# A gated cross-attention and expert layer: two stages as one program, with four PSUM banks for each

## The chip, the core and the metric

The kernel runs on one core of a Trainium2 chip. The metric is the device time of one execution in microseconds. The engines of a core are TensorE (PE, with its weight loads PEld), VectorE (DVE), ScalarE (ACT), GpSimdE (POOL) and SyncE (SP), which here only issues DMAs. Each engine works through its own queue in order and meets the others at semaphores.

## The reference

64 batches of 128 tokens with 256 features pass through cross-attention (16 heads of 16) and a mixture of 16 experts, in which each group of 8 batches gives 64 tokens per batch to each expert.

```python
x = x + tanh(g_xattn[0]) * attention(layernorm(x), ctx, ctx)   # rope on q and k, softmax, Wo
h = layernorm(x)
probs = softmax((silu(h @ router_w1) @ router_w2).T, axis=-1)  # per batch: 16 experts x 128 tokens
weights, tokens = top_k(probs, 64)                             # weights normalised to sum 1
gate = silu(h[tokens] @ w1)                                    # per expert, F = 512
out = (gate * (h[tokens] @ w2)) @ w3
x = x + tanh(g_ffn[0]) * scatter_add(tokens, out * weights)
```

## The kernel before

Every fp32 matmul is done in three passes of fp16 high and low halves (`three_pass`, L42), so each operand is split once by a ScalarE copy (the high half, `high`) and a VectorE or GpSimdE subtraction (the low half).

**Stage one, `attention_phase`.** A software pipeline over t = -5 to 67. Iteration t does the scores, the softmax and the weighing of V for batch t, the projections for batches ahead of it (x is turned for t + 3, v is projected for t + 2), and for batches behind it the output projection (t - 2) and the router (t - 3, t - 4). The scores come in four chunks of four heads. A chunk passes from TensorE's `scores` (S_ps, L517) to VectorE's `minima` (L817), ScalarE's `exps` (L686), TensorE's `turn_p` (PT_ps, L526), ScalarE's `p_high` (L663), VectorE's `p_low` (L823) and TensorE's `weigh_v` (small_ps). S_ps and PT_ps have two banks each. Routing of a group (logits turned, softmax, eight rounds of max and replace, places) is laid over the eight iterations from t = 12 + 8g. H, POS, WT and AUX keep the tokens and the routing of all groups in SBUF.

**Stage two, `expert_phase`.** 128 units, one for each group and expert; four units of one group make a quad. A unit has four f-iterations. In each of them TensorE does six gate matmuls (`up`, G_ps), six value matmuls (V_ps), twelve down matmuls of the unit before (`down`, Y_ps), and gathers a sixteenth of the next quad's tokens with a one-hot matrix (`gather`, X_ps, L1130, from `pick`). ScalarE does Silu from G_ps (L1229), VectorE the product with V_ps (L1303), ScalarE and GpSimdE split it (L1200, L1345). VectorE weighs the rows of Y_ps (L1275), and GpSimdE adds them to the output with an indirect DMA (`add_rows`, L1335). G_ps, V_ps and Y_ps have two banks each, X_ps and sel_ps one. At the end of each unit `select` (L1171) fetches weights and row numbers of the slots into sel_ps, and VectorE's `slots_of` reads them: two sums (L1285) and a cast to slot_row (L1290). `picks` (L1263) makes a quarter of the next quad's one-hot matrix at f = 0.

The 512 KB of each of a unit's three weight matrices come from DRAM in fp32 for each unit anew (SP, L1117) and are split by ScalarE (L1200) and VectorE (L1250), 384 times in all.

Of the kernel before, what the change touches and what calls it, by code (L numbers as in the profile page):

```python
# [5 lines left out]
F32 = mybir.dt.float32  # L6
F16 = mybir.dt.float16
# [18 lines left out]
SEL = 6  # L26
HI, LO = 0, 1
# [19 lines left out]
def attention_phase(nc, io, keep, dims):  # L47

    NB, D, E, RH = dims["NB"], dims["D"], dims["E"], dims["RH"]
    K = D // P
    ctx = ExitStack()
    with ctx:
# [8 lines left out]


        ident = sb("ident", [P, P])  # L70
        ident16 = keep["ident16"]
        rope = sb("rope", [P, 2, 2, HD])
        w_raw = sb("w_raw", [P, 4, K, D])
        WT4 = sb("WT4", [P, 4, 2, K, D], F16)
        rw1_raw = sb("rw1_raw", [P, K, RH])
# [4 lines left out]
        bvo = sb("bvo", [P, 2, D])  # L80
# [4 lines left out]
        bvT = sb("bvT", [P, 2, K, P], F16)  # L85
        bias = sb("bias", [P, D])
        bias_hi = sb("bias_hi", [P, D], F16)
        bias_lo = sb("bias_lo", [P, D], F16)
        bias_row0 = sb("bias_row0", [P, D], F16)
# [7 lines left out]


# [13 lines left out]
        qkr = sb("qkr", [P, 2 * D])  # L112
# [4 lines left out]
        V = sb("V", [P, 2, 2, HEADS, HD + 1], F16)  # L117
# [14 lines left out]
        L = sb("L", [P, NB, E])  # L132


        Lg = sb("Lg", [P, P])
# [18 lines left out]
        S_ps = [bank("S0_ps"), bank("S1_ps")]  # L154
        PT_ps = [bank("PT0_ps"), bank("PT1_ps")]
        qk_bank = bank("qk_bank")
        small = bank("small_ps")
        vo_bank = bank("vo_bank")
        T_ps = bank("T_ps")
        att_ps = small[:, 0:HEADS * (HD + 1)].rearrange("p (h d) -> p h d", d=HD + 1)  # L160
        r1_ps = T_ps[:, 0:P]
        r2_ps = T_ps[:, P:P + E]
        v_ps = vo_bank[:, 0:D]
        o_ps = vo_bank[:, D:2 * D]
# [5 lines left out]
        s_ident16_set = sem("ident16_set")  # L170
# [68 lines left out]
        s_tk_copy = sem("tk_copy")  # L239
# [19 lines left out]
        s_aux_held = sem("aux_held")  # L259
        SMALL_IN = 16 * 11  # L260

        FIRST, ROUTED = -5, GB + 4
        NG = NB // GB
        ROUNDS = TOP // 8
        assert GB == 8 and ROUNDS == 8 and NG > 1

        def slots(eng, step):  # L270

            parts = ["softmax", "probabilities"] + ["rounds"] * 4 + ["weights", "places"]
            for t in range(FIRST, NB + 4):
                g, k = (t - ROUTED) // GB, (t - ROUTED) % GB
                if t < ROUTED:
                    step(t, t % 2)
                else:
                    step(t, t % 2, parts[k], g, 2 * (k - 2))

        def has(n):  # L280
            return not isinstance(n, int) or 0 <= n < NB
# [4 lines left out]

        block = ctx.enter_context(nc.Block())

        @block.sync
        def _(sp):  # L290
            sp.dma_start(ident[:, :], io["ident"]).then_inc(s_ident_in, 16)
# [13 lines left out]
            sp.dma_start(keep["iota"][:, :], io["iota"]).then_inc(s_small_in, 16)  # L305
            sp.dma_start(rows_in[:, :, :], io["rows"].rearrange("p (n c) -> p n c", c=3)).then_inc(s_small_in, 16)

            def step(t, par):
                if has(t + 4):
                    n = t + 4  # L310
                    need(sp, s_xT_ps, n - 1)
                    need(sp, s_c_in_done, 16 * n)
                    sp.dma_start(c_in[:, par, :], io["ctx"][n]).then_inc(s_c_in_done, 16)
                if has(t - 3):
                    n = t - 3
                    sp.wait_ge(s_h_lo, n + 1)
                    need(sp, s_r1, n)
                    need(sp, s_hT_in, 16 * n)
                    sp.dma_start_transpose(hT[:, :, :, :].rearrange("p a k q -> p (a k) q"),
                                           keep["H"][:, n, :, :].rearrange("p a d -> p (a d)")  # L320
                                           ).then_inc(s_hT_in, 16)
                if has(t - 1):
                    n = t - 1
                    need(sp, s_x1_done, n - 1)
                    need(sp, s_xr_in, 16 * n)
                    sp.dma_start(x_res[:, 1 - par, :], io["x"][n]).then_inc(s_xr_in, 16)
                if has(t - 2):
                    n = t - 2
                    need(sp, s_x1_out, 16 * n)
                    sp.wait_ge(s_x1_done, n + 1)  # L330
                    sp.dma_start(io["out"][n], x1[:, par, :]).then_inc(s_x1_out, 16)
                if has(t - 1):
                    n = t - 1
# [6 lines left out]
                if has(t + 6):  # L340
                    n = t + 6
                    need(sp, s_xn_ready, n - 1)
                    sp.wait_ge(s_x_in_done, 16 * n)
                    sp.dma_start(x_in[:, par, :], io["x"][n]).then_inc(s_x_in_done, 16)
                if has(t + 2):
                    n = t + 2
# [4 lines left out]
                    sp.dma_start_transpose(QT[:, par, :, :], QS[:, :, :, :].rearrange("p h s d -> p (h s d)")  # L351
                                           ).then_inc(s_qT_in, 16)
                    sp.dma_start_transpose(KT[:, par, :, :], KS[:, :, :, :].rearrange("p h s d -> p (h s d)")
                                           ).then_inc(s_kT_in, 16)

            for t in range(FIRST, NB + 4):
                step(t, t % 2)
# [3 lines left out]
        def _(pool):  # L361
# [12 lines left out]
            for g in range(NG):  # L374
                cells = keep["AUX"][:, g, :, :, :].rearrange("p u b c -> p u b c")[:, :, :, 3:6]
                pool.tensor_copy(cells, rows_in[:, GB * g:GB * (g + 1), :].unsqueeze(1).broadcast_to(
                    [P, E, GB, 3]))

            def split_weights(g):

                cells = keep["AUX"][:, g, :, :, :]
                w = keep["WT"][:, g, :, :]
                left = [w_left[:, k, :].rearrange("p (u b) -> p u b", b=GB) for k in range(2)]
                pool.wait_ge(s_tk_keep, g + 1)
# [11 lines left out]

            def rstd(t):

                cols = slice(0 if has(t + 5) else 1, 2 if has(t - 2) else 1)
# [15 lines left out]
            def by_head(a):  # L415
                return a.rearrange("p (c h j) -> p c h j", c=2, j=HD)

            def halves(a):
                return a.rearrange("p (c h t j) -> p c h t j", c=2, t=2, j=HD // 2)

            def step(t, par, part=None, g=None, r=None):
                if has(t - 3):
                    n = t - 3
                    pool.wait_ge(s_h_sb, n + 1)
                    pool.tensor_copy(keep["H"][:, n, HI, :], h32[:, :]).then_inc(s_h_hi, 1)
                    pool.wait_ge(s_h_hi, n + 1)
                    pool.tensor_tensor(keep["H"][:, n, LO, :], h32[:, :], keep["H"][:, n, HI, :],
                                       ALU.subtract).then_inc(s_h_lo, 1)
                if has(t + 2):
                    n = t + 2  # L430
                    pool.wait_ge(s_qk_sb, n + 1)
                    need(pool, s_rot, n)
                    pool.tensor_tensor(
                        by_head(rot_a[:, :]), by_head(qk[:, :]),
                        rope[:, 0, :, :].unsqueeze(2).broadcast_to([P, 2, HEADS, HD]), ALU.mult)
                if has(t - 4):
                    n = t - 4
                    pool.wait_ge(s_r_act, n + 1)
                    need(pool, s_r2, n)
                    pool.tensor_tensor(aT[:, HI, :], r_a[:, :], zeros[:, :], ALU.add).then_inc(s_a_hi, 1)  # L440
                if has(t + 2):
                    n = t + 2
                    for half in range(2):
                        a = pool.tensor_tensor(
                            halves(rot_b[:, :])[:, :, :, half, :], halves(qk[:, :])[:, :, :, 1 - half, :],
                            rope[:, 1, :, half * 8:half * 8 + 8].unsqueeze(2).broadcast_to([P, 2, HEADS, 8]),
                            ALU.mult)
                    a.then_inc(s_rot_sin, 1)
                if has(t - 4):
                    n = t - 4  # L450
                    pool.wait_ge(s_a_hi, n + 1)
                    pool.tensor_tensor(aT[:, LO, :], r_a[:, :], aT[:, HI, :],
                                       ALU.subtract).then_inc(s_a_lo, 1)
                if has(t + 2):
                    n = t + 2
                    pool.wait_ge(s_rot_sin, n + 1)
                    need(pool, s_qk_hi, n)
                    need(pool, s_qk_lo, n)
                    pool.tensor_tensor(qkr[:, :], rot_a[:, :], rot_b[:, :], ALU.add).then_inc(s_rot, 1)
                if has(t - 1):  # L460
                    n = t - 1
                    pool.wait_ge(s_att_hi, n + 1)
                    need(pool, s_attT_in, 16 * n)
# [962 lines left out]
```

## Time and profile before

| | |
|---|---|
| time, median of 3 | 2942.45 us (2940.49 to 2945.43) |
| the profiled execution | 2947.7 us, of which 2945.9 us are the span |
| attention, to the first gate matmul | 811.7 us |
| TensorE busy over the span | 94% |
| VectorE, ScalarE, GpSimdE busy | 64%, 62%, 68% |
| DMA | 358 MB, 122 GB/s |

Times within a profile are microseconds from the span's start. A timeline's row gives the start of a merged run of instructions, its length, the engine, the line, what it writes and reads, and how often; in square brackets stands the idle time of the engine ahead of it and what ended that. Matmuls are pipelined: a run's length holds the way through the array of its last matmul, so the next run starts before the length is over. The clock is that which TensorE was granted, with 1.00 for 2.4 GHz and 0.50 for 1.2 GHz.

### The profile page before, as it was taken

What the parts mean: (1) busy time and instruction counts of PE and PEld (TensorE: products, weight loads), DVE (VectorE), ACT (ScalarE), POOL (GpSimd) and SP (SyncE); (2) the same over time, 40 slices, a digit from 0 to 9 for tenths busy, and PEclk for the clock granted to TensorE, in tenths of its full rate; (3) what the DMA queues carried; (4) which work ended last, traced back from release to release, by engine and by line L of the source; (5) the groups of instructions that cost most, each with busy time, mean ns of one, the idle gap of its engine ahead of it and who ended that gap; (6) DMA issues with size and microseconds to landing.
All of it is one profiled execution on the core that took longest, in us unless ns stands there. A gap on an engine that the chain in (4) does not pass through costs nothing.

```text
span 2945.9 us, 63178 instructions
## 1 busy us (share of the span) xinstructions
PE 2767.9 (94%) x21424; PEld 1813.0 (62%) x21424; DVE 1893.2 (64%) x3589; ACT 1820.5 (62%) x3756; POOL 2010.6 (68%) x1994
## 2 busy tenths in 40 slices
PE   5888888888599999999999999999999999999998
PEld 4766666666356666666666666666666666666665
DVE  4888898888655555555555555555555555555554
ACT  4888888888465555555555555555555555555553
POOL 5888778877356666666666666666666666666666
PEclk8999999988699999999999999999999999999999
DMA  3655565554356565555556555555556555565554
GB/s 88 127 121 119 112 120 116 117 112 105 72 123 131 125 131 126 126 132 125 132 120 132 125 131 126 126 132 125 132 120 132 126 131 126 126 132 125 132 126 79
DMA packets 455869, 358.41 MB, mean 122 GB/s; under 512 B 224128, under 2 KB 390016, under 8 KB 455552
## 3 DMA queue, kind: packets, MB, share of 16 engines
q1 hardware_dynamic: 381824, 287.23, 36.1%
q0 software_dynamic: 73728, 67.14, 20.1%
q8 instruction: 176, 2.88, 0.4%
q14 instruction: 141, 1.16, 0.1%
HBM read 228.43 MB, written 75.50 MB: 103 GB/s over the span
## 4 chain that ended last, share of the span: by engine, by line
PE 72%; ACT 0%; POOL 0%; DVE 0%; issue 0%; POOLq 0%
PE Y_ps L42 23%; PE G_ps L42 23%; PE V_ps L42 23%; PE X_ps L1130 4%; PE sel_ps L1171 0%; ACT X L1200 0%; POOL out_dram L1335 0%; ACT W L1200 0%; POOL U L1345 0%; DVE Y L1275 0%; DVE pick L1263 0%; POOLq L1334 0%
## 5 line engine op out<-in xcount | busy, mean ns | idle before, releaser
L1345 POOL TENSOR_TENSOR U<-u,U 128x512 f16<-128x512 f32 x512 | 643.1, 1256 | 641.5 <-ACT U L1200 641.5
L1335 POOL DMA_INDIRECT out_dram<-Y,slot_row x512 | 805.1, 1573 | 85.2 <-issue 80.7
L1200 ACT ACTIVATE X<-X_ps 128x512 f16<-128x512 f32 x500 | 298.8, 598 | 820.0 <-PE X_ps L1130 820.0
L1250 DVE SCALAR_TENSOR_TENSOR W<-w_raw,W 128x1024 f16<-128x1024 f32 x384 | 470.5, 1225 | 491.0 <-ACT W L1200 491.0
L42 PE MATMUL Y_ps<-W,U 128*128 128x256 f16 x6144 | 754.0, 273 | 1.8 <-POOL U L1345 1.8
L42 PE MATMUL G_ps<-X,W 128*128 128x512 f16 x3072 | 747.5, 379 | 2.2 <-ACT X L1200 2.2
L42 PE MATMUL V_ps<-X,W 128*128 128x512 f16 x3072 | 746.9, 379 | 0.0
L42 PEld LDWEIGHTS Y_ps<-W,U 128*128 128x128 f16 x6144 | 601.0, 98 | 173.3 <-issue 2.0
L42 PEld LDWEIGHTS V_ps<-X,W 128*128 128x128 f16 x3072 | 300.8, 98 | 363.0 <-issue 1.0
L42 PEld LDWEIGHTS G_ps<-X,W 128*128 128x128 f16 x3072 | 290.6, 98 | 254.2 <-ACT X L1200 2.7
L1303 DVE SCALAR_TENSOR_TENSOR u<-V_ps,sg 128x512 f32<-128x512 f32 x512 | 351.1, 686 | 144.1 <-PE V_ps L42 142.0
L1275 DVE TENSOR_SCALAR Y<-Y_ps,slots 128x256 f32<-128x256 f32 x512 | 247.7, 484 | 263.8 <-PE Y_ps L42 262.4
L1200 ACT ACTIVATE W<-w_raw 128x1024 f16<-128x1024 f32 x384 | 402.3, 1048 | 0.0
L1229 ACT ACTIVATE sg<-G_ps 128x512 f32<-128x512 f32 x512 | 302.4, 591 | 102.4 <-PE G_ps L42 102.3
L686 ACT ACTIVATE Pr<-S_ps,mn 128x128 f32<-128x128 f32 x1024 | 291.8, 370 | 62.6 <-DVE mn L817 58.1
L1200 ACT ACTIVATE U<-u 128x512 f16<-128x512 f32 x512 | 320.9, 627 | 4.5 <-DVE u L1303 3.6
L1130 PE MATMUL X_ps<-pick,H 128*128 128x256 f16 x1000 | 191.4, 273 | 6.0 <-DVE pick L1263 4.9
L817 DVE TENSOR_REDUCE mn<-S_ps 128x4 f32<-128x512 f32 x256 | 173.4, 677 | 14.9 <-PE S_ps L517 14.8
L823 DVE TENSOR_TENSOR PT<-PT_ps,PT 128x512 f16<-128x512 f32 x256 | 170.5, 666 | 7.0 <-ACT PT L663 3.4
L526 PE MATMUL PT_ps<-ident,Pr 128*128 128x128 f32 x1024 | 172.8, 296 | 1.0 <-ACT Pr L686 1.0
L42 PE MATMUL small_ps<-V,PT 128*128 128x17 f16 x3072 | 118.5, 172 | 48.8 <-DVE PT L823 47.5
L663 ACT ACTIVATE PT<-PT_ps 128x512 f16<-128x512 f32 x256 | 155.6, 608 | 11.8 <-PE PT_ps L526 11.7
(138 smaller groups left out, 2709.5 us busy)
## 6 DMA issues: line engine op xcount, KB each, us to landing
w_raw<-in_w_dram SPq DMA_DIRECT2D x384, 512.0 KB, 3.6
x_in<-in_x_dram SPq DMA_DIRECT2D x64, 128.0 KB, 2.2
c_in<-in_ctx_dram SPq DMA_DIRECT2D x64, 128.0 KB, 2.6
x_res<-in_x_dram SPq DMA_DIRECT2D x64, 128.0 KB, 2.3
out_dram<-x SPq DMA_DIRECT2D x64, 128.0 KB, 2.0
out_dram<-Y,slot_row POOLq DMA_INDIRECT x512, 3.8
QT<-QS SPq DMA_TRANSPOSE x64, 3.3
KT<-KS SPq DMA_TRANSPOSE x64, 3.2
```

The costliest lines, as they stand in the source:

```text
L42: mm = eng.matmul(out, stationary(a, k), moving(b, k), start=(first and n == 0), stop=(last and n == len(todo) - 1), skip_group_check=True)
L526: mm = pe.transpose(PT_ps[c % 2][:, h * P:(h + 1) * P], Pr[:, c % 2, h, :], ident[:, :])
L686: a = act.activation(Pr[:, c % 2, h, :], S_ps[c % 2][:, h * P:(h + 1) * P], ACT.Exp, bias=mn[:, c % 2, h:h + 1], scale=-1.0)
L817: dve.tensor_reduce(mn[:, c % 2, :], S_ps[c % 2][:, :].rearrange("p (h k) -> p h k", h=4), AX_X, ALU.min).then_inc(s_min_done, 1)
L1130: mm = pe.matmul(dst[:, 256 * k:256 * (k + 1)], keep["H"][:, GB * group_of(q) + b, part, k * P:(k + 1) * P], pick[:, par, b // 2, :, b % 2 ...
L1200: return act.activation(out, in_, ACT.Copy, scale=scale)
L1229: act.activation(sg[:, f % 2, :], G_ps[f % 2][:, :], ACT.Silu, scale=1.0 / W_UP).then_inc(s_silu_done, 1)
L1250: return dve.scalar_tensor_tensor(out=out, in0=in_, scalar=scale, in1=hi, op0=ALU.mult, op1=ALU.subtract)
L1275: dve.tensor_scalar(Y[:, t, :], Y_ps[t % 2][:, 0:D], slots[:, i % 2, t, 0:1], None, ALU.mult).then_inc(s_y_sb, 1)
L1303: dve.scalar_tensor_tensor(out=u32[:, f % 2, :], in0=V_ps[f % 2][:, :], scalar=1.0 / W_UP, in1=sg[:, f % 2, :], op0=ALU.mult, op1=ALU.mult ...
L1335: pool.indirect_dma_start(out=out_rows, out_offset=bass.IndirectOffsetOnAxis(ap=slot_row[:, i % 2, t:t + 1], axis=0), in_=Y[:, t, :], in_o ...
L1345: pool.tensor_tensor(U[:, i % 2, LO, f, :], u32[:, f % 2, :], U[:, i % 2, HI, f, :], ALU.subtract).then_inc(s_u_lo, 1)
```

## The change

Both stages become one function. Iterations t = -5 to 15 run as before, with the routing of group 0 drawn into t = 12 to 15. Then come the 128 units, and iteration t = 16 + u // 2 of attention is spread over the eight f-iterations (s = 0 to 7) of units u and u + 1. The units from 104 on have no attention beside them. In the merged part each stage has four PSUM banks: one for the scores, one for P turned, one for weighing V, and one (M_ps) for all other attention matmuls in turn; one each for G, V, X, and one for Y and the selection together. Silu becomes Tanh on ScalarE and a product on VectorE (`gate`). The selection of unit u - 1 is made behind the first gate matmuls of unit u. Weights are split for the first 16 units alone; the halves are written to DRAM and loaded again in fp16 for each later unit. H is a ring of 24 batches.

```diff
+        banks = [bank(f"bank{b}") for b in range(8)]
+        small, M_ps = banks[2], banks[3]
+        vo_bank, T_ps = banks[6], banks[7]
+        G_ps, V_ps, Y_ps, X_ps = banks[4:8]
+        sel = Y_ps[:, D:D + TILES * 2 * SEL].rearrange("p (t b c) -> p t b c", t=TILES, b=2)
+        def S_bank(n, c):
+            return banks[0] if n >= START or c % 2 == 0 else banks[4]
...
+            def next_weights(m, u):
+
+                if u < E:
+                    keep_split(m, u)
+                    if u + 1 < E:
+                        load(m, u + 1)
+                elif u < UNITS:
+                    reload(m, u)
...
+            for u in range(UNITS):
+                for f in range(FC):
+                    t, s = START + u // 2, 4 * (u % 2) + f
+                    if (u, f) > (0, 0):
+                        u_low(*previous(u, f))
+                    if previous(u, f)[0] >= 1:
+                        add_rows(previous(u, f)[0] - 1, previous(u, f)[1])
...
+                    if s == 2:
+                        rotate_cos(t + 2)
+                    if s == 3:
+                        rotate_sin(t + 2)
+                    if s == 4:
+                        rotate_sum(t + 2)
...
+            def up_gate(u, f):
+                if f == 0:
+                    if u % QE == 0:
+                        pe.wait_ge(s_x_sb, 4 * (u + 4))
+                    split_ready(pe, 0, u)
+                need(pe, s_gate_done, 4 * u + f)
...
+            for u in range(UNITS):
+                q, i, t = u // QE, u % QE, START + u // 2
+                for f in range(FC):
+                    s = 4 * (u % 2) + f
+                    g, k = routed(t)
+                    up_gate(u, f)
+                    if f == 0 and u:
+                        select(u - 1)
+                    if s == 1:
+                        scores(t, 1)
+                    if s == 3:
+                        scores(t, 2)
+                    if s == 5:
+                        scores(t, 3)
+                    if s == 7:
+                        scores(t + 1, 0)
+
+                    up_value(u, f)
+                    if s == 0:
+                        turn_x(t + 3)
...
+                    if s == 2:
+                        weigh_v(t - 1, 3)
+                        project_out(t - 2)
+                    if s == 3:
+                        project_qk(t + 3)
+                    if s == 4:
+                        weigh_v(t, 0)
+                        route_2(t - 4)
+                    if s == 5:
+                        route_1(t - 3)
+                    if s == 6:
+                        weigh_v(t, 1)
+                        project_v(t + 2)
...
+                    if u:
+                        down(u - 1, f)
+                    if s == 0:
+                        weigh_v(t - 1, 2)
+                        turn_p(t - 1, 3)
+                    if s == 2:
+                        turn_p(t, 0)
+                    if s == 4:
+                        turn_p(t, 1)
+                    if s == 6:
+                        turn_p(t, 2)
...
+            def gate(u, f):
+                dve.wait_ge(s_th_done, 4 * u + f + 1)
+                dve.scalar_tensor_tensor(out=sg[:, f % 2, :], in0=sg[:, f % 2, :], scalar=1.0, in1=G_ps[:, :],
+                                         op0=ALU.add, op1=ALU.mult).then_inc(s_gate_done, 1)
...
+                    if previous(u, f)[0] >= 1:
+                        weighted(previous(u, f)[0] - 1, previous(u, f)[1])
+                    if f == 0 and u:
+                        slots_of(u - 1)
+                    if f == 0 and q + 1 < NQ:
+                        picks(q + 1, i)
+                    if s == 0:
+                        p_low(t - 1, 2)
+                        route_gate(t - 4)
+                    if s == 1:
+                        x_low(t + 3)
+                        x_stats(t + 5)
+                    if s == 2:
+                        p_low(t - 1, 3)
+                        x_moments(t + 5)
+                    if s == 3:
+                        add_att(t - 2)
+                        divide(t - 1)
+                        att_out(t - 1)
+                    if s == 4:
+                        bias_qk(t + 3)
+                        p_low(t, 0)
+                        h_stats(t - 2)
...
+                    gate(u, f)
...
+                    gated(u, f)
+                    if f == 0 and u < E:
+                        weights(2, u)
+                    if f in (1, 2) and u + 1 < E:
+                        weights(f - 1, u + 1)
```

## Rows read from the trace of the kernel before

**Rows 1.** Windows: length, busy by engine, granted clock, DMA share, GB/s.

```profile
811.70:2932.70 2121.00, 2119.23 (x13789) 1311.72 (x13790) 1222.16 (x1912) 1192.54 (x1903) 1406.58 (x1022) 1.00 0.58 127
216.00:745.80 529.80, 448.53 (x5432) 349.54 (x5431) 472.25 (x1181) 438.44 (x1313) 423.23 (x674) 0.91 0.56 114
```

**Rows 2.** Timeline of TensorE over one expert unit.

```profile
1499.91 1.46 PE L42 MATMUL G_ps<-X,W 128*128 128x512 f16 x6
1501.20 1.46 PE L42 MATMUL V_ps<-X,W 128*128 128x512 f16 x6
1502.50 1.47 PE L42 MATMUL Y_ps<-W,U 128*128 128x256 f16 x12
1503.81 0.38 PE L1130 MATMUL X_ps<-pick,H 128*128 128x256 f16 x2
...
1516.48 1.46 PE L42 MATMUL G_ps<-X,W 128*128 128x512 f16 x6
```

**Rows 3.** Timeline of TensorE between the two stages.

```profile
795.58 0.48 PE L605 MATMUL qk_bank<-ident,t_pos 128*128 128x128 f32 x1 [9.88 <-DVE t_pos L908]
...
811.72 2.74 PE L42 MATMUL G_ps<-X,W 128*128 128x512 f16 x6 [2.22 <-ACT X L1200]
```

**Rows 4.** Timeline of TensorE over one attention iteration (t = 11).

```profile
161.66 0.46 PE L42 MATMUL small_ps<-V,PT 128*128 128x17 f16 x12
...
162.44 0.60 PE L526 MATMUL PT_ps<-ident,Pr 128*128 128x128 f32 x4
...
164.05 0.28 PE L576 MATMUL vo_bank<-bias_row,sixteen 32*128 32x256 f16 x1
...
164.93 0.60 PE L526 MATMUL PT_ps<-ident,Pr 128*128 128x128 f32 x4
...
165.79 1.49 PE L42 MATMUL qk_bank<-WT,xT 128*128 128x256 f16 x12
167.11 0.45 PE L42 MATMUL small_ps<-V,PT 128*128 128x17 f16 x12
167.41 0.22 PE L42 MATMUL T_ps<-rw,aT 128*128 128x16 f16 x3
...
168.87 0.49 PE L42 MATMUL T_ps<-hT,rw 128*128 128x128 f16 x6
170.25 0.83 PE L42 MATMUL vo_bank<-WT,xT 128*128 128x256 f16 x6 [0.89 <-DVE V L781]
170.92 0.60 PE L526 MATMUL PT_ps<-ident,Pr 128*128 128x128 f32 x4
```

**Rows 5.** Groups of the page: busy us, mean ns, idle before and its end.

```profile
L1303 DVE SCALAR_TENSOR_TENSOR u<-V_ps,sg 128x512 f32<-128x512 f32 x512 | 351.1, 686 | 144.1 <-PE V_ps L42 142.0
...
L1229 ACT ACTIVATE sg<-G_ps 128x512 f32<-128x512 f32 x512 | 302.4, 591 | 102.4 <-PE G_ps L42 102.3
```

**Rows 6.** Timeline of VectorE, two steps of 128x512 in a row.

```profile
257.09 0.69 DVE L823 TENSOR_TENSOR PT<-PT_ps,PT 128x512 f16<-128x512 f32 x1
257.70 0.68 DVE L976 SCALAR_TENSOR_TENSOR qk<-qk_bank,bqk 128x512 f32<-128x512 f32 x1
```

**Rows 7.** Timeline, VectorE's cast and GpSimdE, at two units' ends.

```profile
1007.82 1.84 DVE L1290 CAST slot_row<-slots 128x4 uint32<-128x4 f32 x1
1007.91 1.72 POOL L1345 TENSOR_TENSOR U<-u,U 128x512 f16<-128x512 f32 x1
...
1057.32 0.31 DVE L1290 CAST slot_row<-slots 128x4 uint32<-128x4 f32 x1
```

**Rows 8.** Timeline of GpSimdE, the sum of the rotation.

```profile
165.97 1.28 POOL L459 TENSOR_TENSOR qkr<-rot_a,rot_b 128x512 f32<-128x512 f32 x1
```

**Rows 9.** Timeline of TensorE around two falls of its clock.

```profile
435.20 0.33 PE L605 MATMUL qk_bank<-ident,t_pos 128*128 128x128 f32 x1 [1.44 <-DVE t_pos L908]
...
436.01 0.61 PE L517 MATMUL S_ps<-KT,QT 64*128 64x128 f16 x4
...
443.90 0.39 PE L517 MATMUL S_ps<-KT,QT 64*128 64x128 f16 x4
...
744.60 1.46 PE L42 MATMUL vo_bank<-WT,xT 128*128 128x256 f16 x6 [0.80 <-DVE V L781]
```

More of the change, by code:

```diff
@@ L26 @@
 SEL = 6
+RING = 24
+START = 16
+FIRST = -5
 HI, LO = 0, 1
@@ L259, in attention_phase @@
         s_aux_held = sem("aux_held")
-        SMALL_IN = 16 * 11
[L265 to L278, printed above, removed]
+        s_aux_rows = sem("aux_rows")
@@ L413, in rstd @@
                                        ALU.mult).then_inc(s_ln1_shift, 1)
[L415 to L463, printed above, removed]
-                    pool.tensor_tensor(att16[:, LO, :], att[:, :, :].rearrange("p h d -> p (h d)"),
-                                       att16[:, HI, :], ALU.subtract).then_inc(s_att_lo, 1)
-                if part == "places":
-                    split_weights(g)
-                if has(t + 5) or has(t - 2):
-                    rstd(t)
-                if has(t + 2):
-                    n = t + 2
@@ L482, in _ @@
+            u_low(UNITS - 1, FC - 1)
+            add_rows(UNITS - 2, FC - 1)
+            for t in range(TILES):
+                add_rows(UNITS - 1, t)
+            for t in range(TILES):
+                pool.wait_ge(s_added[t], 16 * UNITS)
         @block.tensor
@@ L655, in _, with gather @@
-            slots(pe, step)
-            turn_logits(NG - 1, NB + 4)
-            turn_routing(NG - 1, NB + 4)
+                if t < START:
+                    pe.wait_ge(s_qk_sb, t + 4)
+                else:
+                    m_free(t, "routing")
+                pe.transpose(M_ps[:, 0:P], t_pos[:, :], ident[:, :])
+                pe.transpose(M_ps[:, P:2 * P], t_wt[:, :], ident[:, :]).then_inc(s_tk_T2, 1)
+            def gather(q, j, dst=X_ps, spare=1):
+                b, half = j // 2, j % 2
+                n = GB * (q // QE) + b
+                pe.wait_ge(s_pick_set, 4 * q + b // 2 + 1)
+                need(pe, s_x_sb, 16 * q + j + 1 - spare)
+                for k in range(K):
+                    mm = pe.matmul(dst[:, 256 * k:256 * (k + 1)], H[:, n % RING, half, k * P:(k + 1) * P],
+                                   pick[:, q % 2, b // 2, :, b % 2, :], start=True, stop=True)
+                mm.then_inc(s_x_ps, 1)
@@ new lines, in down @@
+            def down(u, t):
+                if t == 0:
+                    split_ready(pe, 2, u)
+                    pe.wait_ge(s_sel_sb, u + 1)
+                need(pe, s_y_sb, 4 * u + t)
+                for k in range(FC):
+                    if t == 0:
+                        pe.wait_ge(s_u_hi, 4 * u + k + 1)
+                        pe.wait_ge(s_u_lo, 4 * u + k + 1)
+                    mm = three_pass(pe, Y_ps[:, 0:D], lambda a, k: U[:, u % 2, a, k, t * P:(t + 1) * P],
+                                    lambda b, k: W3[:, u % 2, b, k, :], [k], k == 0, k == FC - 1)
+                mm.then_inc(s_y_ps, 1)
@@ new lines, in select @@
+            def select(u):
+                if u % E == 0:
+                    pe.wait_ge(s_aux_rows, u // E + 1)
+                    pe.wait_ge(s_aux_col, 3 * (u // E + 1))
+                need(pe, s_y_sb, 4 * u)
+                need(pe, s_sel_sb, u)
+                for t in range(TILES):
+                    mm = pe.matmul(sel[:, t, :, :], pick[:, u // QE % 2, t, u % QE, :, :],
+                                   AUX[:, u // E % 2, u % E, 2 * t:2 * t + 2, :],
+                                   start=True, stop=True, skip_group_check=True)
+                mm.then_inc(s_sel_ps, 1)
@@ L660, in _ @@
+            select(UNITS - 1)
+            for f in range(TILES):
+                down(UNITS - 1, f)
         @block.scalar
@@ L778, in _ @@
+            u_high(UNITS - 1, FC - 1)
         @block.vector
@@ L990, in step @@
-                routing(3, part, g, r)
-                if has(t + 1):
-                    minima(t + 1, 0)
-                if has(t - 2):
-                    n = t - 2
-                    dve.wait_ge(s_ln_rstd, n + 8)
-                    need(dve, s_h_lo, n)
-                    norm_apply(h32[:, :], x1[:, par, :], 1).then_inc(s_h_sb, 1)
-            slots(dve, step)
-            for part in ("softmax", "probabilities"):
-                for at in range(4):
-                    routing(at, part, NG - 1, None)
@@ L1359, in flamingo_kernel @@
[L1359 to L1374 removed]
+                dve.wait_ge(s_sel_sb, u + 1)
@@ L1377 @@
+            weighted(UNITS - 2, FC - 1)
+            slots_of(UNITS - 1)
+            for f in range(TILES):
+                weighted(UNITS - 1, f)
 _INS = {
```

1479 lines of the change are left out of this document (800 added, 679 removed).

## The prediction

> **What bounds the kernel now.** I read the windows first, since a share over the whole span mixes two stages. In the expert stage TensorE is busy 2119.23 of 2121.00 us at a granted clock of 1.00 (the 2.4 GHz level): nothing but TensorE's own work sets its length. In the attention stage TensorE is busy 448.5 of 529.8 us at a mean clock of 0.91, with VectorE (472.3) and ScalarE (438.4) as loaded [rows 1]. 46 iterations (t = 16 to 61) lie in that window: 11.52 us each. So attention has holes that expert matmuls could fill, and the expert stage has VectorE, ScalarE and GpSimdE half idle. TensorE's own work is then the floor of any merged order, and I read it off the timeline of TensorE, from start to start, which leaves out the pipelined ends. An expert unit takes 16.57 us (1499.91 to 1516.48): per f 1.29 for the gate matmuls, 1.30 for value, 1.31 for down, the rest for the gather and, once a unit, the selection [rows 2]. No row of it shows a wait.
>
> **The change part by part.**
>
> *What goes.* Iterations t < 16 stay. From the start of t = 16 (216.0 us) to the first gate matmul (811.7 us) the kernel before spends 595.7 us [rows 1, 3]; this stretch is taken out.
>
> *What comes back: attention's matmuls*, at the full clock and back to back, from the timeline of one batch [rows 4]: one chunk's turn of P and scores 0.86 (164.93 to 165.79), weighing V 0.30 (167.11 to 167.41); four chunks 4.64. Turning x is 0.48 (161.66 to 162.44 less 0.30), the q and k projections 1.32, bias and output 0.88, v 0.67; the first router step about 0.34 (0.49 less a pipelined end of 0.15), the second 0.08 (0.22 likewise). Left to do at t = 16: 48 batches of chunks (222.7), 45 of x, q and k (81.0), 46 of v (30.8), 50 of output (44.0), 51 and 52 of the router (21.5), and seven routing turns of 0.4 (2.8): **403 us**.
>
> *The change-over.* Group 0's routing is drawn into t = 12 to 15 (some 6 us of VectorE in a stage that VectorE bounds; I take 4), one us is waited for its last product, then 16 gathers and evictions run alone. Before, 16.1 us lay between the last routing turn and the first gate matmul [rows 3], 5 of them at a block's end and 2 for weight splits on ScalarE, both gone here: 9 to 10 stay. Sum **15 us**, between 10 (routing hidden) and 22 (nothing saved).
>
> *Units.* 128 x 16.57 us stay as they are if the single banks keep up. In a bare f the gate matmuls end 1.46 us after their start; tanh takes what Silu took (0.59), the new VectorE product what the old one took (0.69) [rows 5]; with the hand-overs the bank is free at 2.85, and its next use is at 4.12. The value bank is read from 2.85 to 3.5 and wanted at 5.4; the Y bank is read from 4.1 to 4.6 and wanted at 6.7. Slack 1.2 us or more: no cost. If that cover goes, each 0.1 us of lateness costs 41 us over the 416 shared f. At the end, four down steps share one bank and pay three hand-overs of 0.7: **2 us**.
>
> *Weight splits.* 384 of them on ScalarE and VectorE become 48, and 80 of 128 units' worth would only have freed engines that TensorE does not wait for [rows 1]: nothing. The reloads have the same bytes (512 KB). On SP they wait for TensorE to leave a buffer, and the attention's loads and transposes queue behind them; the shortest of these ways, h to the router, has five f (over 20 us) between issue and use. Nothing, with 0 to 20 us as the bound for a late transpose.
>
> *A new wait.* I walked each engine's queue through the eight f of an iteration. One order fails. At the start of every unit VectorE reads the selection that TensorE makes **after** the gate matmuls of f = 0, and everything behind it on VectorE waits: the cast to slot_row, the picks, and, in the fifth f, bias_qk and then p_low(t, 0). TensorE's weigh_v(t, 0) stands in the same f right behind the value matmuls and needs that p_low. From the gate's start: selection done 1.55, sums 1.95, cast 2.0, picks 2.07, bias_qk 2.67, p_low 3.28 to 3.95 (a 128x512 step follows the one before after 0.61 [rows 6]), weigh_v at 4.09. TensorE could have begun it at 2.69. The wait is **1.40 us**, at least. Down, the next turn of P and the gather queue behind it.
>
> The cast can make it longer. It mostly takes 0.31 us, but 1.84 when a GpSimdE tensor operation starts beside it (1007.82 and 1007.91): it ends with that operation [rows 7]. In the fifth f GpSimdE does add_rows at 0.5 to 1.6 and then the sum of the rotation, 1.28 us long [rows 8], so the cast at 2.0 meets it and ends near 2.85. That gives **2.25 us**; 2.7 if add_rows holds GpSimdE longer. The Trainium skill (Advanced Engine Details and Errata, VectorE Performance Modes) says that VectorE's second SBUF port is shared with GpSimdE and that they block each other in two-port modes. The trace agrees (1.84 against 0.31); without that rule the time would be the first rival's. I take 2.25 because the nearest row shows the cast held.
>
> 48 iterations have such a chunk: 48 x 2.25 = **108 us** (67 to 130).
>
> *The clock.* After a gap of 1.44 us on TensorE a scores step took 0.61 instead of 0.39 us: the clock had gone to its lower level (1.2 GHz) [rows 9]. A gap of 0.89 us left it alone [rows 4]. Over the attention window the mean of 0.91 is 48 us lost in some twenty dips, 2.4 us each [rows 1] (the one at 744.60 is the last of them, a v step of 1.46 instead of 0.83 us [rows 4, 9]). A gap of 2.25 us can do that too; against it stands that the 43 us around it are dense, as attention's are not. I take a dip in 4 of 10: 48 x 0.4 x 2.4 = **46 us**, between 0 and 48 x 3.6 = 173 (the longest dips last some 7 us at half speed).
>
> *Sum.* 2945.9 - 595.7 + 15 + 403 + 2 = 2770 us, the floor; with 108 + 46 it is 2924 us of span. The profiled execution took 2947.7 us for its 2945.9 of span, and the median is 5.2 less than that, so I take 3.4 off the span: **2921 us**.
>
> **The rivals.**
>
> *The cast is not held* (GpSimdE comes later than I place it). Then the wait is 1.40 and too short for a dip: 2770 + 67 = 2837 of span, which is **2834 us**. For it: most casts before take 0.31 [rows 7].
>
> *The clock oscillates* (the slower side). Each gap brings a dip of the long kind: 2770 + 108 + 173 = 3051, **3048 us**. The change loses once gap and dip together cost 176 / 48 = 3.7 us in an iteration, so from 1.4 us of dip upwards. For it: the gap of 1.44 was followed by a long dip [rows 9]. Against it: expert matmuls fill the time on both sides. The Trainium skill (TensorE: Matmul & The Clock Gate, A second HAM failure mode: psum-queue depth-cycling) describes a kernel whose turns through PSUM banks left short idles and made the clock go up and down; halving the banks invites this. By the rule the time would be this rival's; the attention window's clock of 0.91 agrees that it happens in this kernel, the expert stage's 1.00 does not.
>
> *The single banks are late* where attention's pieces stand ahead of the gate product on VectorE. Half a us in two of eight f: 52 x 2 x 0.5 = 52 us more, **2973 us**. Against it: by my walk the closest f (the first of an iteration) has 0.6 to 1.1 us to spare.
>
> *The overlap does not happen*: some wait across the queues (a transpose behind a reload, say) makes attention cost in the merged loop what it cost alone, 11.5 us a batch instead of 8.4. That is 48 x 3.1 = 149 us on the floor of 2770, with the gap 3027 of span, **3024 us**. I give it little, since the queues that I walked have no such wait.
>
> **How the numbers follow.** Forecast 0.45 (2875 without a dip to 2990 with one of 2.4 us each), cast free 0.16, oscillating clock 0.20, late banks 0.12, no overlap 0.07. A measurement here can tell about 0.2% (6 us) from no change. The forecast's own spread puts 0.30 of its 0.45 below 2937, 0.07 within, 0.08 above; with the 0.16 of the free cast, and 0.03 and 0.01 of a merged loop without overlap: faster 0.49, same 0.08, slower 0.43. The sign is thus nearly open, and I say so: 176 us would be gained, and 3.7 us per iteration give them all back. The range for 8 in 10 is 2835 to 3045.
>
> **What would show it.** The first gate matmul at about 231 us; in the merged stretch a PE period of 33.1 + 8.4 + gap per iteration (45 us); one idle of about 2 us per iteration before weigh_v's small_ps, released by VectorE's PT; the cast slot_row at 0.3 or near 1 us; a clock of 0.95 to 0.99 in that stretch and 1.00 in the 24 last units, which still take 16.57 us each. Idle before G_ps released by sg, or before V_ps and Y_ps, would show the single banks wrong. Idle released by a DMA would show the SP queue wrong.

## The result and the profile after

| | before | after |
|---|---|---|
| time, median of 4 | 2943.53 us (2940.49 to 2945.43) | 3019.82 us (3019.46 to 3020.15) |
| ratio, 95% interval | | 1.0261 (1.0246 to 1.0276) |
| span of the profiled execution | 2945.9 us | 3018.2 us |
| first gate matmul | 811.72 us | 237.43 us |

The change makes the kernel 2.6% slower, where 0.8% faster was forecast. The time lies within the range that was given; the sign is wrong.

The page of the kernel after: its first line, the busy time of each engine with its share of the span, and the granted clock in 40 slices.

```profile
span 3018.2 us, 62658 instructions
...
PE 2790.7 (92%) x21424; PEld 1816.6 (60%) x21424; DVE 1861.9 (62%) x3757; ACT 1554.2 (51%) x3418; POOL 2050.3 (68%) x1994
...
PEclk7989999999999999999999999999999999999999
```

TensorE was busy 94% of a shorter span before, so the loss is idle time and slow matmuls on TensorE. The windows (length, busy time of each engine, granted clock, DMA share, GB/s) tell where:

```profile
600.00:2200.00 1600.00, 1487.83 (x11416) 968.73 (x11413) 960.35 (x1958) 801.90 (x1791) 1086.09 (x1051) 0.95 0.54 119
...
2400.00:2560.00 160.00, 158.45 (x1160) 100.04 (x1158) 90.43 (x185) 73.98 (x147) 109.47 (x99) 1.00 0.55 129
```

In the merged stretch 112 of 1600 us are idle and the clock is 0.95; near its end both are nearly whole. In [rows 1] the expert stage had no idle and 1.00, the attention stage 0.91. What TensorE waited for (total, times, longest; the arrow names the engine and line that ended the wait), over the whole span:

```profile
PE bank L45 <- DVE PT L1284: 157.4, 64, 3.7
PE bank L45 <- DVE xT L1310: 10.8, 3, 7.3
PE bank L45 <- DVE V L1235: 9.7, 12, 1.6
```

One wait is nearly all of it: VectorE's low half of P, before weighing V. The groups that answer to [rows 5] (busy us, mean ns, idle before):

```profile
L1460 DVE SCALAR_TENSOR_TENSOR sg<-sg,bank 128x512 f32<-128x512 f32 x512 | 351.0, 685 | 564.8 <-ACT sg L1154 563.3
...
L1154 ACT ACTIVATE sg<-bank 128x512 f32<-128x512 f32 x512 | 305.5, 597 | 341.6 <-PE bank L45 340.5
```

The tanh takes 0.60 us and the new product 0.69, what Silu and the old product took, and no wait of TensorE on a gate, value or Y bank is among those above. The timeline of one fifth f (t = 25), all engines, with the idle of an engine ahead of a row in brackets:

```profile
676.72 0.48 DVE L1443 TENSOR_SCALAR Y<-bank,slots 128x256 f32<-128x256 f32 x1 [1.83 <-PE bank L45]
676.74 1.46 PE L45 MATMUL bank<-X,W 128*128 128x512 f16 x6
...
678.03 1.58 POOL L636 DMA_INDIRECT out_dram<-Y,slot_row  x1 [1.24 <-DVE Y L1443]
678.03 0.24 PE L931 MATMUL bank<-AUX,pick 128*128 128x12 bf16 x4
678.14 1.46 PE L45 MATMUL bank<-X,W 128*128 128x512 f16 x6
...
678.32 0.37 DVE L1451 TENSOR_REDUCE slots<-bank 64x8 f32<-64x24 f32 x2 [1.11 <-PE bank L931]
678.73 2.21 DVE L1456 CAST slot_row<-slots 128x4 uint32<-128x4 f32 x1
...
679.06 1.84 POOL L573 TENSOR_TENSOR rot_a<-rot_a,rot_b 128x512 f32<-128x512 f32 x1
...
680.85 0.68 DVE L1432 TENSOR_TENSOR pick<-POS,iota 128x512 f16<-128x512 f16 x1
681.56 0.69 DVE L1358 SCALAR_TENSOR_TENSOR qk<-bank,bqk 128x512 f32<-128x512 f32 x1
682.17 0.68 DVE L1284 TENSOR_TENSOR PT<-bank,PT 128x512 f16<-128x512 f32 x1
...
683.00 0.47 PE L45 MATMUL bank<-V,PT 128*128 128x17 f16 x12 [3.40 <-DVE PT L1284]
...
683.40 2.72 PE L45 MATMUL bank<-W,U 128*128 128x256 f16 x12
...
687.19 2.20 PE L45 MATMUL bank<-X,W 128*128 128x512 f16 x6
```

It is the chain that the prediction walked: selection behind the gate matmuls, sums, cast, pick, bias_qk, p_low, weigh_v. The cast to slot_row takes 2.21 us (678.73 to 680.94) and ends 0.04 us behind GpSimdE's rotation sum (680.90). Behind the gap the twelve down matmuls take 2.72 us where [rows 2] shows 1.47: the clock is at its lower level (1.2 GHz), and the gate matmuls at 687.19 still show part of it.

### The profile page after: what moved, and what is told of

It is laid out like the page before. It is cut to its first block and busy times, and to the rows that moved or that the text cites. A ratio compares the mean times of both kernels' runs of the same rounds, so it can differ in the third digit from the quotient of the medians.

```text
span 3018.2 us, 62658 instructions
## 1 busy us (share of the span) xinstructions
PE 2790.7 (92%) x21424; PEld 1816.6 (60%) x21424; DVE 1861.9 (62%) x3757; ACT 1554.2 (51%) x3418; POOL 2050.3 (68%) x1994
## 5 line engine op out<-in xcount | busy, mean ns | idle before, releaser
L45 PE MATMUL bank<-X,W 128*128 128x512 f16 x6144 | 1477.3, 383 | 1.5 <-ACT X L1037 1.5
L45 PEld LDWEIGHTS bank<-X,W 128*128 128x128 f16 x6144 | 582.9, 99 | 582.0 <-issue 27.4
L45 PE MATMUL bank<-W,U 128*128 128x256 f16 x6144 | 789.2, 280 | 2.3 <-DVE Y L1443 1.7
L1460 DVE SCALAR_TENSOR_TENSOR sg<-sg,bank 128x512 f32<-128x512 f32 x512 | 351.0, 685 | 564.8 <-ACT sg L1154 563.3
L45 PEld LDWEIGHTS bank<-W,U 128*128 128x128 f16 x6144 | 609.0, 100 | 123.4 <-DVE Y L1443 2.6
L1154 ACT ACTIVATE sg<-bank 128x512 f32<-128x512 f32 x512 | 305.5, 597 | 341.6 <-PE bank L45 340.5
L1037 ACT ACTIVATE X<-bank 128x512 f16<-128x512 f32 (+1 forms) x513 | 302.4, 595 | 319.0 <-PE bank L890 312.5
L1443 DVE TENSOR_SCALAR Y<-bank,slots 128x256 f32<-128x256 f32 x512 | 246.7, 482 | 349.0 <-PE bank L45 346.3
L1469 DVE SCALAR_TENSOR_TENSOR u<-bank,sg 128x512 f32<-128x512 f32 x512 | 351.8, 687 | 25.9 <-PE bank L45 1.0
L1073 ACT ACTIVATE Pr<-bank,mn 128x128 f32<-128x128 f32 x1024 | 291.7, 377 | 12.2 <-DVE mn L1277 11.8
```

Source lines behind the costliest of these rows:

```text
L45: mm = eng.matmul(out, stationary(a, k), moving(b, k), start=(first and n == 0), stop=(last and n == len(todo) - 1), skip_group_check=True)
L1037: return act.activation(out, in_, ACT.Copy, scale=scale)
L1073: a = act.activation(Pr[:, c % 2, h, :], S_bank(n, c)[:, h * P:(h + 1) * P], ACT.Exp, bias=mn[:, c % 2, h:h + 1], scale=-1.0)
L1154: act.activation(sg[:, f % 2, :], G_ps[:, :], ACT.Tanh, scale=0.5 / W_UP).then_inc(s_th_done, 1)
L1443: dve.tensor_scalar(Y[:, t, :], Y_ps[:, 0:D], slots[:, u % 2, t, 0:1], None, ALU.mult).then_inc(s_y_sb, 1)
L1460: dve.scalar_tensor_tensor(out=sg[:, f % 2, :], in0=sg[:, f % 2, :], scalar=1.0, in1=G_ps[:, :], op0=ALU.add, op1=ALU.mult).then_inc(s_gat ...
```

## The experiments

All are edits of the changed kernel, timed beside the kernel before. **The theory:** the hold of VectorE by the rotation sum makes most of the gap, and the gap makes the clock fall; without both, the merge would have gained what the floor said. **The rivals:** the cast itself is the matter; VectorE's queue is simply too long there; the single banks or the reloads cost; the falls of the clock belong to the merged loop and not to the gap.

### e1: the cast goes behind the gated product

```diff
-                dve.tensor_copy(slot_row ...)          # in slots_of, first on VectorE in f = 0
...
                     gated(u, f)
+                    if f == 0 and u:
+                        rows_of(u - 1)                 # the cast alone
```

> The changed kernel with one instruction moved: VectorE's cast to slot_row goes from the head of f = 0 to behind the gated product of f = 0. Theory (the cast is held by GpSimdE's rotation sum and holds picks, bias_qk and p_low behind it): the idle before weigh_v's matmuls falls from 3.40 to about 1.25 us, because the wait for the selection stays; 48 x 2.15 = 103 us go, and with the shorter gap some or all of the clock's falls too, so 2850 to 2920 us. Rival (p_low is late for another reason, ScalarE's p_high or the order alone): idle stays at 3 us or more, 3005 to 3020 us.

3005.54 us, ratio 1.0204 (1.0184 to 1.0224). A miss: only 14 us came back. The timeline of its fifth f, VectorE, GpSimdE and TensorE:

```profile
720.34 2.74 DVE L1432 TENSOR_TENSOR pick<-POS,iota 128x512 f16<-128x512 f16 x1
...
720.68 1.84 POOL L573 TENSOR_TENSOR rot_a<-rot_a,rot_b 128x512 f32<-128x512 f32 x1
...
724.55 0.45 PE L45 MATMUL bank<-V,PT 128*128 128x17 f16 x12 [3.34 <-DVE PT L1284]
```

The pick, 0.68 us above, now takes 2.74 and ends 0.56 us after the rotation sum (722.52), as if it had begun only with that end. So it is not the cast that is slow: whichever of the two stands there first is held. The gap stays, 3.34 us.

### e2 and e3: bias_qk and p_low go ahead of the selection

```diff
+                    if s == 4:
+                        bias_qk(t + 3)
+                        p_low(t, 0)
                     if f == 0 and u:
                         slots_of(u - 1)
...
                     if s == 4:
-                        bias_qk(t + 3)
-                        p_low(t, 0)
                         h_stats(t - 2)
```

e3 has this and e1's edit.

> The changed kernel with bias_qk and p_low(t, 0) of the fifth f-iteration moved ahead of the reading of the selection on VectorE; the cast stays where it is. Theory: no idle before weigh_v any more. The held cast now delays the picks and the gate product of that f instead: idle of 0.5 to 1.5 us before the gather or before the next gate matmuls, 2800 to 2880 us. Rival (p_high is late): idle before weigh_v of 1 us or more stays.

> Both moves: p_low(t, 0) ahead of the selection, the cast behind the gated product. Theory: no idle of TensorE in the merged stretch, the granted clock there at 0.99 or more, an iteration of 41.6 us (2 x 16.57 + 8.4) and 2775 to 2800 us in all, faster than both kernels. Rival (single banks cost too, or the clock falls for other reasons): idle before G_ps, V_ps or Y_ps appears, or the clock stays at 0.95, 2850 us or more.

e2: 2825.9 us, ratio 0.9594 (0.9575 to 0.9613). e3: 2823.31 us, 0.9587 (0.9571 to 0.9603). So the order of two VectorE steps is worth 194 us and turns the sign. The window of e3's merged stretch, and what TensorE waited for in it:

```profile
600.00:2200.00 1600.00, 1576.60 (x12585) 1030.48 (x12582) 1068.76 (x2180) 879.13 (x1980) 1195.98 (x1157) 1.00 0.60 131
```

```profile
PE bank L45 <- DVE sg L1462: 22.6, 35, 0.7
PE bank L45 <- ACT r_z L1065: 0.6, 3, 0.2
```

The gap before weigh_v is gone, and the clock is 1.00. The hold itself is still there, on a pick off the path but for the next gate product (in e3):

```profile
1530.18 1.71 POOL L625 TENSOR_TENSOR U<-u,U 128x512 f16<-128x512 f32 x1
...
1531.28 0.68 DVE L1358 SCALAR_TENSOR_TENSOR qk<-bank,bqk 128x512 f32<-128x512 f32 x1
...
1532.88 2.74 DVE L1432 TENSOR_TENSOR pick<-POS,iota 128x512 f16<-128x512 f16 x1
...
1533.22 1.84 POOL L573 TENSOR_TENSOR rot_a<-rot_a,rot_b 128x512 f32<-128x512 f32 x1
...
1536.74 1.47 PE L45 MATMUL bank<-X,W 128*128 128x512 f16 x6 [0.65 <-DVE sg L1462]
```

bias_qk, with one input in PSUM, keeps its 0.68 us beside a GpSimdE operation. The 0.65 us at 1536.74 are a single bank (G) that comes free late.

### e4: the rotation sum goes one f later

```diff
-                    if s == 4:
-                        rotate_sum(t + 2)
                     if s == 5:
+                        rotate_sum(t + 2)
                         att_low(t - 1)
```

> The changed kernel with GpSimdE's rotation sum moved from the fifth f-iteration to the sixth; VectorE's order is untouched. Theory (the sum holds the cast by the port): the cast takes 0.3 us, idle before weigh_v 1.25 us, 2850 to 2920 us, as with the cast moved. Rival (the cast is slow whatever GpSimdE does, or add_rows holds it): the cast stays at 2 us and the time at 3005 to 3020 us.

2871.7 us, ratio 0.975 (0.973 to 0.9769). VectorE's order is that of the changed kernel; GpSimdE alone is moved. Timeline of its fifth f, and the window of the merged stretch:

```profile
657.46 0.36 DVE L1455 CAST slot_row<-slots 128x4 uint32<-128x4 f32 x1
...
657.54 0.69 DVE L1431 TENSOR_TENSOR pick<-POS,iota 128x512 f16<-128x512 f16 x1
...
659.70 0.45 PE L45 MATMUL bank<-V,PT 128*128 128x17 f16 x12 [1.37 <-DVE PT L1283]
```

```profile
600.00:2200.00 1600.00, 1546.29 (x12341) 1013.41 (x12339) 975.43 (x2117) 865.27 (x1936) 1166.50 (x1129) 1.00 0.58 128
```

Cast and pick are back at 0.36 and 0.69, the gap is 1.37, which is the 1.40 that the prediction worked out for a cast that isn't held, and the clock stays at 1.00. The hold by the rotation sum is thus shown as the cause of the other 2 us. The changed kernel has an iteration that says the same with nothing moved: add_rows comes later there, the sum begins behind the cast, the cast takes 0.17 us, the gap is 1.37, and no fall follows.

```profile
1573.17 0.17 DVE L1456 CAST slot_row<-slots 128x4 uint32<-128x4 f32 x1
...
1574.84 1.85 POOL L573 TENSOR_TENSOR rot_a<-rot_a,rot_b 128x512 f32<-128x512 f32 x1
...
1575.41 0.45 PE L45 MATMUL bank<-V,PT 128*128 128x17 f16 x12 [1.37 <-DVE PT L1284]
```

### e5: all three moves

> All three moves at once: bias and low half of P ahead of the selection on VectorE, the cast to row numbers last, and GpSimdE's sum of the rotation one f later. Theory (the idle of 0.65 us that is left ahead of the value matmuls is the gate product queued behind a pick which the rotation sum holds): the pick is back at 0.69 us, the idle goes, an iteration takes 41.6 us instead of 42.46, and the time is 2775 to 2800 us. Rival (the idle comes from the length of VectorE's queue ahead of the gate product, with or without a hold): the gate product stays late and the time stays at 2810 to 2830 us.

2798.66 us, ratio 0.9513 (0.9497 to 0.9528), the fastest of all. (The idle of which the expectation speaks stands ahead of the next gate matmuls, not the value matmuls.) Its merged stretch:

```profile
600.00:2200.00 1600.00, 1594.61 (x12788) 1050.49 (x12787) 1034.51 (x2208) 890.82 (x2011) 1207.33 (x1173) 1.00 0.60 133
```

TensorE is busy 1594.61 of 1600 us with single banks, and an iteration takes 41.64 us. That is the merge at its floor.

### e6 and e10: the weights split for every unit, as before

e6 is made on e3, e10 on the changed kernel.

```diff
-                if u < E:
+                if u < UNITS:
                     keep_split(m, u)                   # without the store to DRAM
-                    if u + 1 < E:
+                    if u + 1 < UNITS:
                         load(m, u + 1)
-                elif u < UNITS:
-                    reload(m, u)
```

> On the version with two moves (bias and low half of P first, cast last; 2823 us): the weights come in fp32 and are split by ScalarE and VectorE for all 128 units, as in the kernel before, and nothing is kept in DRAM. Theory (the change's reloads were worth nothing, since TensorE does not wait for those engines): 2815 to 2835 us. Rival (336 more splits of some 1 to 2 us on VectorE and ScalarE make the gate product and the pieces of attention late, which single banks do not forgive): 0.5 us or more in each of three f of 52 iterations' two units, 2980 us or more, with idle of TensorE released by VectorE's gate product.

> The changed kernel with the weights in fp32 and split for all 128 units, as in the kernel before (nothing kept in DRAM); order of VectorE and GpSimdE as changed. On the version without the gap this cost 39 us. If the splits cost their VectorE and ScalarE time wherever the merged loop is full: 3020 + 39 = 3059 us. If the gap of 3.4 us per iteration leaves these engines the time that the splits need (the prediction's nothing): 3015 to 3030 us.

e6: 2862.11 us, ratio 0.9727 (0.9708 to 0.9747), 39 us over e3. e10: 3027.46 us, ratio 1.0286 (1.0256 to 1.0316), whose interval overlaps that of the changed kernel. What TensorE waited for in e6's merged stretch (600 to 2200 us):

```profile
PE bank L45 <- DVE sg L1448: 21.1, 32, 0.7
PE bank L45 <- ACT r_z L1051: 14.4, 37, 0.6
PE bank L45 <- DVE PT L1270: 8.0, 11, 1.3
PE bank L877 <- DVE pick L1418: 4.2, 7, 0.9
```

Against e3 the wait for ScalarE's r_z has grown from 0.6 to 14.4 us and the last two are new: small waits on a fuller VectorE and ScalarE. So the reloads are worth 39 us in a merged loop without the gap. With the gap their worth can't be told from nothing in the time, but the splits aren't free there either. The window of e10's merged stretch and one of its waits:

```profile
600.00:2200.00 1600.00, 1475.82 (x11366) 961.59 (x11365) 1271.34 (x2158) 972.41 (x1987) 1167.46 (x1045) 0.97 0.56 118
```

```profile
PE bank L45 <- ACT r_z L1051: 12.9, 34, 0.4
```

TensorE idles 124 us of the 1600, where it was 112 in the changed kernel, which has no wait for r_z there. Against that stands a clock of 0.97 instead of 0.95: falls come in 27 of 34 iterations, as often as in the changed kernel, but shorter. So the gap covers the splits in part (12 us more idle here, 27 more in e6 than in e3), and shorter falls make up for the rest. Why they are shorter, the runs don't show.

### e7 to e9: the gap made longer by VectorE's own work

On e4; in each merged iteration one, two or three more steps of 128x512 on VectorE ahead of bias_qk, into tiles that nothing reads (fp32 in e7 and e8, fp16 in e9).

```diff
                 need(dve, s_rot_sin, n)
+                for k in range(1 if n >= START + 3 else 0):    # e8: 2, e9: 3
...
+                    dve.scalar_tensor_tensor(out=pad[k], in0=M_ps, scalar=1.0 / W_UP, in1=bqk, ...)
                 dve.scalar_tensor_tensor(out=qk, ...)
```

> On the version with the rotation sum one f later (2872 us, one gap of 1.33 us on TensorE per iteration, no falls of the clock): one more 128x512 step on VectorE ahead of bias_qk in each merged iteration, into a tile that nothing reads. The gap grows by 0.65 us to about 2.0, near the 2.25 that the prediction sized. If such a gap leaves the clock alone: 2872 + 45 x 0.65 = 2901 us. By the prediction's 4 dips in 10 of 2.4 us: 2945 us. If a gap of this size brings a dip of 1.9 us in every iteration: 2985 us.

> The same with two more steps: the gap grows by 1.3 us to about 2.65. If it leaves the clock alone: 2872 + 45 x 1.3 = 2931 us. With 4 dips in 10 of 2.4 us: 2974 us. With a dip of 1.9 us in every iteration, as beside the gaps of 3.4 us of the changed kernel: 3016 us.

> The version with the rotation sum one f later, with three more 128x512 steps on VectorE ahead of bias_qk, into fp16 tiles that nothing reads: one gap of about 3.2 us per iteration, nearly that of the changed kernel (3.4), but made by VectorE's own work and with nothing held by GpSimdE. If the length of the gap alone sets the falls of the clock, they come in most iterations as in the changed kernel (1.9 us per iteration): 2872 + 45 x (1.85 + 1.8) = 3036 at most, 2990 or more. If the falls of the changed kernel belong to something else beside the gap (the hold, the GpSimdE operations), they stay at 0.5 us per iteration as beside gaps of 1.97 and 2.57 us: 2872 + 45 x (1.85 + 0.4) = 2973 us.

e7: 2914.89 us, ratio 0.9907 (0.9886 to 0.9927). e8: 2944.88 us (2933.45 to 2948.83 in 8 runs), 1.0001 (0.9986 to 1.0017). e9: 3052.8 us, 1.0372 (1.0342 to 1.0402): slower than the changed kernel, with a shorter gap. Timelines of TensorE, first of e8, an iteration without a fall and one with a fall:

```profile
1080.31 0.45 PE L45 MATMUL bank<-V,PT 128*128 128x17 f16 x12 [2.57 <-DVE PT L1285]
...
1124.70 0.45 PE L45 MATMUL bank<-V,PT 128*128 128x17 f16 x12 [2.57 <-DVE PT L1285]
...
1126.47 1.06 PE L764 MATMUL bank<-ident,Pr 128*128 128x128 f32 x4
...
1127.75 2.45 PE L45 MATMUL bank<-X,W 128*128 128x512 f16 x6
...
1170.88 0.47 PE L45 MATMUL bank<-V,PT 128*128 128x17 f16 x12 [2.57 <-DVE PT L1285]
```

and of e9:

```profile
1066.46 0.47 PE L45 MATMUL bank<-V,PT 128*128 128x17 f16 x12 [3.16 <-DVE PT L1285]
...
1114.28 0.47 PE L45 MATMUL bank<-V,PT 128*128 128x17 f16 x12 [3.17 <-DVE PT L1285]
...
1114.68 2.72 PE L45 MATMUL bank<-W,U 128*128 128x256 f16 x12
1117.19 1.06 PE L764 MATMUL bank<-ident,Pr 128*128 128x128 f32 x4
```

In e8 the iteration at 1080.31 lasts 44.39 us (to 1124.70), the next, with P's turn at 1.06 us instead of 0.60, 46.18. Done for every iteration between 560 and 2190 us, from the timelines of TensorE (an iteration counts as one with a fall when a row of it runs long as these do; what a fall adds is the mean, without the one iteration of the changed kernel that ends with the short gap of 1575.41):

| kernel | gap | period without a fall, median | iterations with a fall | added by a fall | time |
|---|---|---|---|---|---|
| e5 | none | 41.64 | 0 of 38 | | 2798.66 |
| e4 | 1.37 | 43.20 | 0 of 37 | | 2871.7 |
| e7 | 1.97 | 43.80 | 9 of 36 | 1.6 | 2914.89 |
| e8 | 2.57 | 44.41 | 8 of 35 | 1.6 | 2944.88 |
| e9 | 3.16 | 44.99 | 32 of 33 | 2.8 | 3052.8 |
| changed | 3.40 | 45.23 | 26 of 34 | 2.3 | 3019.82 |

The gap alone brings the falls, with nothing held (in e9's iteration of 1114.28 the cast takes 0.36 us and the pick 0.69): the rival that puts them down to the merged loop falls with e4, e5 and e9. Between 1.37 and 1.97 us they begin, and between 2.57 and 3.16 they go from one iteration in four to nearly all. The period grows by the gap and some 0.2 us. In e9 the one iteration without a fall is the first. Why the changed kernel, with the longer gap, has fewer and shorter falls than e9 is open; the traces don't tell.

## Why the prediction was wrong, point by point

**The floor held, nearly.** The prediction's merge without any gap was 2770 us of span; e5 has 2795.6. Its iteration is 41.64 us where 33.14 + 8.4 = 41.54 were forecast, and a unit without attention takes 16.58 us in the changed kernel (from 2619.74 to 2636.32). Of the 26 us some 13 lie in the first seven iterations, where weights are split beside attention (42.65 to 46.12 us each in e5). The routing of a group adds 1.6 to 1.7 us each time, where 0.4 were forecast, and the change-over has 2.7 of them.

**The change-over** was forecast at 231 us and came at 237.43. In the other kernels it lies between 231.50 (e3) and 238.15 (e8), although what stands ahead of it is the same in e3, e4 and e8. The granted clock doesn't explain it: from 150 to 231 us it is 0.89 in e3 and 0.92 in e4, where the first gate matmul comes at 237.35. The cause is open.

**The single banks cost nothing**, as said. Their slack is real but small: in e3, where a held pick delays the gate product, G's bank costs 22.6 of 1600 us. Nor did the halved banks bring the falls: with the same banks and no gap the clock is 1.00 (e5).

**Weight splits: nothing.** Right for the changed kernel's time (e10), but not for the reason that was named, engines for which TensorE doesn't wait. In the merged loop it does wait for them: without the gap the splits cost 39 us (e6). With it they are covered in part, and shorter falls hide the rest (e10).

**The new wait was the right one**, at the place and by the chain that was walked, and so was the hold of the cast by GpSimdE. **Its size failed.** The step is the sentence that put add_rows at 0.5 to 1.6 and the rotation sum of 1.28 us behind it, so that the cast would end near 2.85. Measured from the gate's start at 676.74, add_rows runs from 1.29 (it follows VectorE's weighing of the same f by 0.83) to 2.87, the sum ends at 4.16 and the cast at 4.20, 1.35 later than forecast. The term that was mis-sized is add_rows, which begins 0.8 us later and takes 1.58 us instead of 1.1. The 1.28 of the sum was nearly right: its record of 1.84 begins 0.55 us before add_rows ends, and 1.29 lie behind that end. An iteration loses 45.23 - 41.64 = 3.59 us instead of 2.25, which is also beyond the 2.7 that was given for an add_rows that holds GpSimdE longer. The idle in 49 gaps is 148.2 us, with 0.18 each some 157, against 108: 49 us missed. The sign named for a held cast, "near 1 us", missed as well: it takes 2.21.

The Trainium skill (Advanced Engine Details and Errata, GPSIMD Details) says that GpSimdE's interface to SBUF conflicts with VectorE instructions in two-port modes or with two SBUF inputs. The prediction used only the first half. The runs agree on two SBUF inputs: in e1 and e3 the pick, which has two, is held (2.74), while bias_qk with one input in PSUM is not (0.68). That the cast, with one input, was held (2.21) goes with the first half, but no run shows in which mode it works.

**The clock: right in kind, wrong in size, through the gap.** Forecast were falls in 4 of 10 iterations at 2.4 us, 46 us. Measured are 26 of 34 at 2.3, which over 48 iterations is 48 x 26 / 34 x 2.3 = 84, an estimate: 38 us missed. (The bound of 3.6 us a fall was read too low too: the longest falls of the attention window are not 7 but 10 us long, with a clock of 0.50 from 640.9 to 651.0.) At the gap that I had forecast the term would have been too high instead: e7 and e8 lie on both sides of it, with a fall in one of four at 1.6, or 19 us.

49 and 38, with 6 for the change-over, make 93 us; 3018.2 - 2924 = 94 were missed. What e5's floor has beyond that is not in this sum, because the gap hides most of it: routing a group adds 0.2 to 0.4 us to an iteration of the changed kernel, and 1.6 to 1.7 in e5. **The sign** was said to turn at 3.7 us per iteration for gap and fall together. The changed kernel loses 3.59 + 26 / 34 x 2.3 = 5.3. Had the loss to the gap been 2.25, the kernel would have lain between e7 (43.80 - 41.64 = 2.16) and e8 (2.77), at 2914.89 + 30 x 0.09 / 0.61 = 2919 us, which is nearly the forecast (2921), partly by luck, since the floor was too low and the clock term too high. So one term, off by 1.3 us an iteration, decided it, because the fall of the clock multiplies it. Of the rivals, the oscillating clock (3048 us) came nearest. Falls behind most gaps are what happened, but at 2.3 us instead of 3.6 and behind a longer gap, so that its time is near by luck. Its chance of 0.20 was too low for a wait whose only bound above had been 2.7 us. A cast that isn't held was tried as e4: its gap is as forecast (1.37 in the trace, 1.40 said), and no fall came with it, as said; its span is 2869.7 instead of 2837, of which the floor has 26. The overlap that does not happen has no sign: the period without gap and falls is the floor's.

## What to carry to other kernels

When a step goes into another engine's queue, size the hold by when the other engine's operation ends, not by its duration alone: what stands ahead of it in its own queue, and what that waits for, sets the end (here add_rows, 1.27 us later than placed). And look for every instruction that can be held there: with the cast moved away, the pick was held instead. Price a gap on TensorE with the fall of the clock that it may bring, since that term went here from nothing at a gap of 1.37 us to 2.8 us in nearly every iteration at 3.16. Before a merge is given up, try the order of the queues: the changed kernel is 2.6% slower than before, and with three moved steps and the same work it is 4.9% faster.

## What the runs showed of the hardware that was not expected

Gaps of 1.37 us on TensorE, one in each 43 us of dense matmuls, left the clock at 1.00, although a gap of 1.44 us in the attention stage before had been followed by a fall [rows 9]; gaps of 3.16 us were followed by one in 32 of 33 iterations. The record of an operation on GpSimdE looks longer directly behind an indirect DMA: the rotation sum takes 1.84 us in the 45 of the changed kernel that stand there, and in the 46 of e4 and of e5, where it holds no cast, against 1.27 in the 19 others and in the kernel before. The record begins some 0.55 us before the DMA's ends, so the sum itself is not slower. Not every meeting is a hold: in the kernel before a GpSimdE subtraction begins 0.35 us into a pick (825.69), as the rotation sum does in e1, and the pick keeps its 0.69 us. What decides between the two is open.
